# Attention and FP4 feed-forward block: scores and probes issued by double steps, key low rows on VectorE, output bias on GpSimd

**Trace summary.** The page is one execution under the profiler, slowest core; times in us unless marked ns, Lnnn a source line. Parts: engine busy times, 40 slices in busy tenths (PEclk is TensorE's granted clock), DMA queues, the critical chain, the costliest instruction groups (busy, mean ns, idle before and its releaser), DMA issues.

```text
span 1560.9 us, 30072 instructions
## 1 busy us (share of the span) xinstructions
PE 1429.6 (92%) x9681; PEld 893.8 (57%) x9681; DVE 1140.0 (73%) x3429; ACT 1031.5 (66%) x2195; POOL 707.4 (45%) x1119
## 2 busy tenths in 40 slices
PE   6599999999999999999999999999999999999886
PEld 4255555556565665656556565656655565666554
DVE  3165555887787877787878887877777877888686
ACT  3377776776677766776767766876767766766421
POOL 3054445544454445454545444544454444455400
PEclk9689999999999999999999999999999999999965
DMA  2210111101110111001100011101110011100000
GB/s 70 66 40 18 29 44 32 30 7 53 44 33 18 36 44 33 24 22 54 45 26 25 24 45 36 32 22 48 43 34 12 10 50 44 32 8 9 10 16 12
DMA packets 58645, 49.96 MB, mean 32 GB/s; under 512 B 15621, under 2 KB 43078, under 8 KB 58488
## 3 DMA queue, kind: packets, MB, share of 16 engines
q1 hardware_dynamic: 58488, 48.03, 11.0%
HBM read 10.04 MB, written 4.19 MB: 9 GB/s over the span
## 4 chain that ended last, share of the span: by engine, by line
PE 65%; DVE 12%; issue 9%; ACT 9%; SPq 3%; DMA 1%; POOL 0%; ACTq 0%; DVEq 0%; POOLq 0%
PE values_ps L1315 16%; PE scores_ps L1288 12%; PE rowmax_ps L1272 8%; DVE pair_max L843 3%; PE values_ps L1301 3%; PE values_ps L1321 3%; PE values_ps L1303 3%; ACT prob L654 3%; PE miscB L1348 3%; DVE ctx_t L867 2%; ACT above L598 2%; PE miscB L1334 2%; PE miscB L1337 1%; ACT hq_t L634 1%; PE miscA L1359 1%
## 5 line engine op out<-in xcount | busy, mean ns | idle before, releaser
L545 POOL TENSOR_TENSOR prob_lo<-prob 128x256 f16<-128x256 f32 x1024 | 648.7, 654 | 708.3 <-ACT prob L654 706.9
L654 ACT ACTIVATE prob<-scores_ps 128x512 f32<-128x512 f32 x1024 | 607.3, 602 | 357.7 <-PE scores_ps L1288 354.2
L843 DVE CUSTOM_DVE_ANT_0 pair_max<-rowmax_ps,above 128x512 f32<-128x512 f32 x512 | 348.2, 680 | 324.9 <-PE rowmax_ps L1272 190.9
L1288 PE MATMUL scores_ps<-cq,kk 100*128 100x512 f32 x1024 | 486.2, 476 | 7.2 <-DMA cq<-shift_lo 4.0
L598 ACT ACTIVATE above<-rowmax_ps 128x512 f32<-128x512 f32 x512 | 305.5, 597 | 10.3 <-PE rowmax_ps L1272 10.3
L1288 PEld LDWEIGHTS scores_ps<-cq,kk 100*128 100x128 f32 x1024 | 196.1, 192 | 178.1 <-issue 106.3
L1315 PE MATMUL values_ps<-prob,c_full 128*64 128x512 f32 x1024 | 260.2, 631 | 14.3 <-ACT hq_t L635 14.3
L1272 PE MATMUL rowmax_ps<-kk,cq 98*128 98x512 f32 x512 | 218.2, 426 | 10.5 <-DVE row_max L843 9.7
L1272 PE MATMUL rowmax_ps<-kk_diff,cq 98*128 98x512 f32 x512 | 211.7, 413 | 0.3 <-ACT above L598 0.3
L1301 PEld LDWEIGHTS values_ps<-cval,prob 128*128 128x128 bf16 x2048 | 130.6, 99 | 34.5 <-issue 30.8
L1301 PE MATMUL values_ps<-cval,prob 128*128 128x65 f16 x2048 | 146.2, 196 | 1.5 <-POOL prob_lo L545 1.5
(11 more groups left out here) (231 smaller groups left out, 1939.5 us busy)
## 6 DMA issues: line engine op xcount, KB each, us to landing
kk<-stage_hi SPq DMA_DIRECT2D x128, 66.0 KB
kk<-stage_hi SPq DMA_DIRECT2D x128, 64.0 KB
kk<-stage_lo SPq DMA_DIRECT2D x128, 64.0 KB
kk_diff<-stage_hi SPq DMA_DIRECT2D x64, 66.0 KB
x_in<-in_L_attn_h_t_dram SPq DMA_DIRECT2D x8, 512.0 KB, 4.2
x_res<-in_L_attn_h_t_dram SPq DMA_DIRECT2D x64, 64.0 KB, 1.9
out_dram<-y SPq DMA_DIRECT2D x64, 64.0 KB
cq<-cq SPq DMA_DIRECT2D x8, 392.0 KB
```

Source lines behind the costliest of these rows:

```text
L545: low = pool.tensor_tensor(prob_lo[:, r, part], prob[:, r, part], prob_hi[:, r, part], ALU.subtract)
L654: nc.scalar.activation(prob[:, ring + tile % NRING, :], scores_ps[u % 2][:, :], ACT.Exp).then_inc(prob_ready, 1)
L843: nc.vector.tensor_tensor_reduce(out=pair_max[:, :], in0=rowmax_ps[1][:, :], in1=above[:, j % 2, :], scale=1.0, scalar=LOWEST, op0=ALU.add ...
L1288: mm(to[:, :], kk[h][:, t * P:(t + 1) * P], cq[par][h % 2][:, cols(half)], start=True, stop=True)\
```

**Timings so far.**

- time, median of 3 runs: 1562.3 us (1551.66 to 1566.14)
- the profiled execution: 1562.64 us, span 1560.9 us
- PE busy: 1429.6 us (92%)
- VectorE (DVE) busy: 1140.0 us (73%)
- ScalarE (ACT) busy: 1031.5 us (66%)
- GpSimd (POOL) busy: 707.4 us (45%)
- chain that ended last: PE 65%, DVE 12%, issue 9%, ACT 9%

**Computes.**

```python
c_q  = h_t @ W_DQ + b_DQ                    # h_t = layernorm(x), 8 x 1024 x 128
c_kv = h_t @ W_DKV + b_DKV
q = concat(c_q @ W_UQ + b_UQ, c_q @ W_QR + b_QR)        # per head 128 + 32
k = concat(c_kv @ W_UK + b_UK, h_t @ W_KR + b_KR)
v = c_kv @ W_UV + b_UV
attn = softmax(einsum('bhsd,bhtd->bhst', q, k) * (128 + 32) ** -0.5)
x = x + einsum('bhst,bhtd->bhsd', attn, v) @ W_O + b_O

n = layernorm(x)                            # fp4_linear quantises both operands in blocks of 16
h = silu(fp4_linear(n, w_gate)) * fp4_linear(n, w_up)   # 352 wide
x = x + fp4_linear(h, w_down)
```

**Change tried.**

- TensorE issues two scores, then two probe halves (the relu's half first), and only then the other work of a double step. The loops of ScalarE and VectorE are regrouped to fit; the lead of the probes grows by one step.
- The whole f32 value products are issued in pairs of tiles at four places of a head, and no longer in fours at two.
- The low rows of the keys (6 slots in a batch) are subtracted by VectorE straight from the PSUM bank. The TensorE product with `minus_ident` and the ScalarE copy are gone.
- The attention's output bias is added by GpSimd to the residual tile `x_res` (one 128 x 128 addition for each of the 64 tiles); the one-row TensorE product is gone.
- GpSimd waits, before each low half, for the relu of the same double step too.

The removed lines of VectorE's batch are left out; it ran the same calls at single steps (`probe_step`).

```diff
-    GROUP = 4
+    GROUP, PAIR = 4, 2
...
-    PLEAD = NSTEP + 7
+    PLEAD = NSTEP + 8
...
+            def add_bias(b, j, i):
+                pool.wait_ge(res_loaded[j % 2], 16 * (b * (NT // 2) + j // 2 + 1))
+                pool.tensor_tensor(x_res[:, j % 2, :], x_res[:, j % 2, :], bias_out[:, :], ALU.add).then_inc(res_biased, 1)
...
                         pool.wait_ge(prob_ready, NSTEP * n + u + 1)
+                        if not (last and h + (u + PLEAD) // NSTEP >= H):
+                            pool.wait_ge(above_ready, (NSTEP * n + u + PLEAD) // 2 + 1)
                         for k in range(2):
                             part = slice(k * HALF // 2, (k + 1) * HALF // 2)
                             low = pool.tensor_tensor(prob_lo[:, r, part], prob[:, r, part], prob_hi[:, r, part], ALU.subtract)
                         low.then_inc(prob_lo_ready, 1)
+                        if u == 2 and in_stage(b, h, 1):
+                            add_bias(*tile_of(b, h, 1))
...
-            def kk_low(b, s):
-                act.wait_ge(kk_rest, lows(b, s))
-                rows = GROUPS[s // 3][1] * W
-                nc.scalar.copy(stage_lo[s % 2][0:rows, :], kk_bank[s % 3][0:rows, :]).then_inc(kk_lo_ready, 1)
...
-                        if kk_slot(b, h, u):
-                            kk_high(*kk_slot(b, h, u))
-                        if kk_slot(b, h, u - 1) and kk_slot(b, h, u - 1)[1] % 3 < 2:
-                            kk_low(*kk_slot(b, h, u - 1))
+                        if u in (1, 3) and kk_slot(b, h, u - 1):
+                            kk_high(*kk_slot(b, h, u - 1))
+                        if u == 3 and in_stage(b, h, 1):
+                            copy_context_t(i, STEADY[0])
...
+            def kk_low(b, s):
+                dve.wait_ge(kk_hi_ready, NSLOT * b + s + 1)
+                rows = GROUPS[s // 3][1] * W
+                nc.vector.tensor_tensor(stage_lo[s % 2][0:rows, :], kk_bank[s % 3][0:rows, :], stage_hi[s % 2][0:rows, :].bitcast(F32),
+                                        ALU.subtract).then_inc(kk_lo_ready, 1)
...
-                dve.wait_ge(res_loaded[j % 2], 16 * (b * (NT // 2) + j // 2 + 1))
+                dve.wait_ge(res_biased, i + 1)
                 nc.vector.tensor_tensor(x2[:, j % NX2, :], src[:, 0:D], x_res[:, j % 2, :], ALU.add).then_inc(x2_ready, 1)
...
+                    def reduce_probe(d):
+                        ahead, k = (2 * d + 1 + PLEAD) // NSTEP, (2 * d + 1 + PLEAD) % NSTEP
+                        if not (last and h + ahead >= H):
                             probe_max(n + ahead, h + ahead, k)
...
+                    reduce_probe(0)
+                    if before:
+                        normalize_split(*before)
+                    if low[0]:
+                        kk_low(*low[0])
                     if s3:
                         hquant.exponents()
                     if h == 0 and not last:
                         row_statistics(b + 1, 0)
                     if s3:
                         hquant.steps()
+                    reduce_probe(1)
                     if s3:
                         hquant.add()
                     if h == 4 and not last:
                         key_difference(b + 1, nxt)
                     if weights:
                         wquant.largest()
                     if s3:
+                        hquant.subtract()
+                    reduce_probe(2)
                     if s1:
                         residual(*tile_of(b, h, 1), STEADY[1])
                         statistics2(h, i)
+                    if low[1]:
+                        kk_low(*low[1])
+                    if weights:
+                        wquant.scales()
+                    if s3:
+                        hquant.store().then_inc(hq_ready, 1)
+                        chain_h2.end()
                     if s1:
                         chain_v.wait()
+                        if last and h >= H - 1:
                             nc.vector.memset(pair_max[:, 0:NT], 0.0)
+                    reduce_probe(3)
+                    if s1:
+                        aggregate2()
+                    if before:
+                        move_context(n - 1)
+                    if s1:
+                        variance2(i)
+                    if h == 0 and not last:
+                        row_statistics(b + 1, 1)
                     if not last:
                         if h == 3:
                             keys_low(b + 1, nxt, 0, values_ps[0])
...
                             cq_low(b + 1, nxt, 0, values_ps[0])
                     if weights:
                         wquant.invert()
+                    reduce_probe(4)
+                    if before:
+                        normalize_whole(*before)
+                    if s2:
+                        gate(i - 1, STEADY[3])
+                        up(i - 1, STEADY[4])
                     if h == 0 and not last:
                         statistics(b + 1)
                     if s1:
+                        normalize_x2(h, i)
                     if weights:
                         wquant.divide()
+                    reduce_probe(5)
+                    if not (last and h + 1 >= H):
+                        shift_low(n + 1)
                     if s1:
+                        xquant.largest()
                     if weights:
                         wquant.exponents()
                     if s1:
+                        xquant.scales()
+                        xquant.invert()
+                        xquant.divide()
+                        xquant.exponents()
+                    reduce_probe(6)
                     if weights:
                         wquant.steps()
                     if s1:
                         xquant.steps()
                     if not last:
                         if h == 3:
                             keys_low(b + 1, nxt, 1, miscB)
...
                             cq_low(b + 1, nxt, 1, miscB)
                         if h == 5:
                             split_values(b + 1, nxt, miscB)
+                    if s1:
+                        xquant.add()
+                    if weights:
+                        wquant.add()
+                    if s1:
+                        xquant.subtract()
+                        xquant.store().then_inc(xq_ready, 1)
+                        chain_x.end()
+                    reduce_probe(7)
...
-            def subtract_high(b, s):
-
-                rows = GROUPS[s // 3][1] * W
-                pe.wait_ge(kk_hi_ready, NSLOT * b + s + 1)
-                mm(kk_bank[s % 3][0:rows, :], minus_ident[0:rows, 0:rows], stage_hi[s % 2][0:rows, :], start=False, stop=True,
-                   skip_group_check=True).then_inc(kk_rest, 1)
...
-                pe.wait_ge(prob_ready, NSTEP * n + 2 * (first + GROUP))
-                for t in range(first, first + GROUP):
+                pe.wait_ge(prob_ready, NSTEP * n + 2 * (first + PAIR))
+                for t in range(first, first + PAIR):
...
-                mm(dst[:, 0:D], context_t[:, k * P:(k + 1) * P], wvo[:, k, :], start=(k == 0), stop=False)
-                if k == 0:
-                    return
-                mm(dst[:, 0:D], ones_row[:, :], bias_row[:, :], start=False, stop=True).then_inc(attn_out, 1)
+                part = mm(dst[:, 0:D], context_t[:, k * P:(k + 1) * P], wvo[:, k, :], start=(k == 0), stop=(k == 1))
+                if k == 1:
+                    part.then_inc(attn_out, 1)
...
-                    for u in range(NSTEP):
-                        score(n, h, u, par)
-                        ahead, k = (u + PLEAD) // NSTEP, (u + PLEAD) % NSTEP
-                        if not (last and h + ahead >= H):
-                            probe(n + ahead, (h + ahead) % H, k, par if h + ahead < H else nxt)
-                        slot = kk_slot(b, h, u)
-                        if u == 0 and slot:
-                            if in_stage(b, h - 1, 1):
-                                pe.wait_ge(xq_t_ready, i)
-                            project_kk(*slot, slot[0] % 2)
-                        if u == 5 and not last and h in (3, 4):
-                            pe.wait_ge(values_used[0], n + 1)
-                            (project_keys if h == 3 else project_cq)(b + 1, 0, values_ps[0])
-                        if u == 2:
+                    slots = kk_slot(b, h, 0), kk_slot(b, h, 2)
+                    behind = None if isinstance(b, int) and b == 0 and h == 0 else \
+                        ((b, h - 1) if h > 0 else (b - 1, H - 1))
+                    before = par if h > 0 else nxt
+                    for d in range(NT):
+                        for u in (2 * d, 2 * d + 1):
+                            score(n, h, u, par)
+                        for u in (2 * d, 2 * d + 1):
+                            ahead, k = (u + PLEAD) // NSTEP, (u + PLEAD) % NSTEP
+                            if not (last and h + ahead >= H):
```

(165 more changed lines are left out.)

34 lines of the change are left out of this document (removed).

**After the run.** The edit saved 2.9% of the run time.

The changed kernel took 1515.12 us (median of 4 runs, 1510.23 to 1522.22) against 1561.99 us before (median of 4): a ratio of 0.9713, 95% interval 0.9649 to 0.9777. The forecast was 1518 us.

What follows compares the result with a forecast made beforehand. TensorE was taken to bound the kernel; 26 us (bias) plus 18 us (subtraction) plus zero for double steps gave 1562 - 44 = 1518 us, 8 times in 10 between 1465 and 1575.

Steps and rivals of the forecast that it cites:

- The bias term: On TensorE's chain of waits: the one-row bias product costs 0.41 us a tile, 26 us for 64 tiles.
- The subtraction term: On TensorE: subtracting rounded keys costs a mean 0.385 us, wait on ScalarE's copy included; 48 slots come to 18 us.
- VectorE mostly absorbs the subtractions: On VectorE: 48 subtractions at 0.686 us a pass, about 33 us, mostly absorbed by an engine with 20% slack.
- The double steps come to zero: In the regrouped loop: won ScalarE idling (350.9 us on scores) and losses from later low halves, fuller VectorE cancel; counted zero.
- The rival in the forecast: Bunching delays the second score, VectorE holds banks longer: 0.15 us in 512 double steps, 77 us, 1595 us; slower 0.14.
- GpSimd's later start falls into its idle half: On GpSimd: its 64 additions and later start fall into its idle half; no cost in us was given.

**Why the forecast of a gain of 44 us held, and where its terms did not.**

**The main cause is work taken out of TensorE's stream.** With only the one-row bias product and the subtraction product removed, and the single steps kept, the kernel took 1509.16 us, 0.9701 of the time before (0.9655 to 0.9747); the full change took 1515.12 us, 0.9713 (0.9649 to 0.9777). The forecast had put the whole gain on these two, and that held. It is a statement about the kernel before as the place to start from: with the double steps already made (1541.23 us) the same two removals gave 26 us. TensorE is busy for 94% of the steady stretch. ScalarE's exponentials waited 133 us less for scores in the full change, but its idle time fell by only 16 us in 1300.

**That the sum came so near is in part luck.** The forecast added 26, 18 and 0 us to 44 us. Measured one after the other, bias, subtraction and regrouping came to 36, 13 and -6 us, 43 in all, so an error of 10 us was made up by two others, and the runs do not resolve the last of them from zero.

**The bias term was undersized: 26 us forecast, 36 us measured.** With the bias moved alone the kernel took 1522.16 us, against 1558.4 us for the kernel before in the same session. The forecast read 0.41 us a tile off the chain of waits, the distance from the bias product's start to the next one. That leaves out what the product does to the instructions before it: from the start of the output product to the next score, the stream took 0.95 us with the bias and 0.36 us without. That is 0.59 us a tile, 33 us over 56 tiles.

**The subtraction term was right in its place, and the path behind it was not: 18 us forecast, 13 us measured.** Removing it as well took 1522.16 us to 1509.16 us. Between consecutive scores, the steps 0 to 4 of the heads, where the product stood, became 17.6 us shorter in sum, as forecast; the last step of a head, up to the next head's first score, became 11.7 us longer. That first score waits for the transfer of the softmax shift, and TensorE's wait for it went from 5.3 us with the bias alone moved to 16.2 us with both removed. The forecast had no such term. Why the shift comes late is read from the trace of the full change below; no run changed the order of its queue.

**"VectorE mostly absorbs the subtractions" held in single steps and not quite in double steps.** A pass takes 0.68 us there, as forecast. In single steps the trace shows no wait of TensorE for one. In the full change its weight loads wait 10.0 us in sum, 19 times, for the pass to free the bank that the gate product needs:

```profile
PEld miscA L1337 <- DVE stage_lo L840: 10.0, 19, 0.5
```

**"The double steps come to zero" was near in the sum and wrong in its parts.** On top of the removals, the regrouping measured +6 us (1515.12 against 1509.16), which the intervals do not resolve. On the kernel as it was, it gained 17 us (1541.23 against 1558.4). Inside it stands one lever that the forecast did not see, GpSimd's wait for the relu: without it the changed kernel took 1543.34 us, 28 us more. The rival in the forecast, bunched steps that cost up to 0.15 us each, did therefore not happen as the change stands, but the double steps without this wait gave back most of the gain.

**"GpSimd's later start falls into its idle half" judged the wrong thing.** GpSimd has the time; what counts is whom it meets. With its low halves cut to 16 columns and no wait, the kernel took 1499.19 us instead of 1543.34 us, and VectorE's busy time fell from 1177.5 us to 1055.7 us for the same 3475 instructions. A multiplication of the quantiser takes 301 ns on average with narrow low halves and 568 ns with full ones, while VectorE's row-maximum pass does not change (688 and 684 ns). The wait puts more of each low half beside that pass: 54% of the low halves' time instead of 29%. The multiplication is back at 292 ns then, and another step meets them instead (605 ns, 216 ns without the wait). In the full change VectorE is busy 1144.9 us; without the wait 1177.5 us, and TensorE's weight loads wait 43.0 us instead of 12.3 us for the probe bank that VectorE frees.

The Trainium skill, page "SBUF — State Buffer", section "Who interferes with whom", states that GpSimd shares a port pair with VectorE, that VectorE instructions with two SBUF inputs or in a 2-port mode contend for it while others use their own, and that a reduction never contends on trn2. By that rule the trace agrees for the multiplication of two SBUF tiles, which stretches, and for the reduction (513 and 515 ns) and the pass with one PSUM input, which do not. The scalar step with one SBUF input stretches too (232 to 520 ns). That fits if it runs in a 2-port mode. The profile does not name the mode, but with narrow low halves the step takes 232 ns for 128 columns and 336 ns for 352, half as much a column as the multiplication (301 and 526 ns).

**The wait is good only in the order it was made for.** Put into single steps, where the relu follows the second exponential, it made the kernel with both removals slower, 1533.03 us against 1509.16 us. VectorE's busy time fell by 48 us, but TensorE's weight loads then waited 40.0 us for low halves (0.5 us before).

**The same removals gave 49 us in single steps and 26 us in double steps, and the products themselves are most of the difference.** The table has by how much the intervals between the starts of consecutive scores became shorter in sum (minus: longer) when the two products were taken out, read from the traces:

| interval | single steps | double steps |
|---|---|---|
| steps 0 to 5, where the products stood | 55.0 us | 35.7 us |
| steps 6 to 14 | 4.0 us | -3.9 us |
| step 15, up to the next head's first score | -14.8 us | -7.7 us |
| all 1023 intervals | 44.2 us | 24.1 us |

The bias product cost 0.59 us in front of a score and 0.41 us in front of a value product, which it meets in double steps (from the output product's start to the next instruction 0.95 us with it, 0.54 us without). Over 56 tiles that is 10 us of the 19 us in the first row. The wait for the gate product's bank (10.0 us) falls into the second row.

**What stays open** is the rest of these differences, and the queue. TensorE waits 3.2 us for the shift's transfer in the kernel before, 18.7 us with the double steps alone and 25.7 us in the full change; the queue of DMA issues is 16% of the chain there instead of 3%. In one case the queue issued key transfers from 871.7 us to 888.3 us with no gap above 0.4 us, and the shift's last row started at 889.95 us and landed 2.44 us later, with the score right behind it:

```profile
888.36 0.84 SPq L466
...
889.24 0.66 SPq L472
...
889.95 2.44 DMA cq<-shift_lo
...
892.44 0.82 PE scores_ps L1281 x2
```

A faster head seems to run into a queue that does not get faster. An experiment with the shift's transfer ahead of the key transfers was not made. What the granted clock of TensorE is worth was not tested either. The kernel with only the two removals ran at a mean of 0.958 to 0.967 of full speed and the full change at 0.943 to 0.952, and the kernel before took 1559.8 to 1563.0 us at 0.947 and 1548.3 us at 0.964, so a few of the us between two kernels can go with it.

**What to carry to other kernels.**

Price a small product on the engine that bounds the kernel by the distance between the instructions around it, with and without it, and not by its own piece of the chain: 0.59 us against 0.41 us here. The price holds for the neighbours that it was read with: the same product cost 0.59 us in front of a score and less in front of a value product. Then look at the next thing that can be late: work worth 18 us left TensorE, and two thirds of that came back as a longer last step of the heads. When work goes to an engine with idle time, ask which other engine's operations will run beside it and in which forms. A start can be tied to an event that coincides with an operation that does not contend, but only if its consumer has room for the delay. So such a wait is judged in the final order and not by the busy time that it saves.

**What the runs showed of the hardware that was not expected.**

- A one-row f32 product of 128 columns cost TensorE's stream 0.59 us, more than a score's product of 512 columns (0.23 us from one start to the next on the chain of the kernel before). In front of a value product it cost 0.41 us.
- GpSimd's low halves, at full width instead of 16 columns, added 122 us to VectorE's busy time (1055.7 to 1177.5 us) with no change in VectorE's own program. A scalar step with one SBUF input and a scalar more than doubled (232 to 520 ns), although it has no second tensor input.
- GpSimd's own addition of 128 x 128 took 488 ns in single steps with both products removed, 734 ns in the changed kernel and 502 ns in the changed kernel without the wait for the relu. So it is the later start that stretches it. Which VectorE operation it meets there was not shown.
